# Two head groups scored from unsplit q and k, matmuls without a reader in the attention-only steps, and another order of the prologue

## The edit

It does five things. Head groups 0 and 1 of the first block are scored from q and k that aren't split: 16 rows of float32 to a head, moved by 4 transfers to each half of a group (`move_whole`), and the matmul reads them as float32 and not as fp32r. Before the first scores, 14 matmuls whose result nobody reads are issued, and three more in each step before 24 in which PE has no projection. In the prologue the input and the weights are split in smaller pieces, DVE makes the rotated halves straight into their target, and preparation of constants comes behind the rotations. The first three weight slots are split by POOL at steps 8, 13 and 18 and no longer at 4, 7 and 10; the other nine are split by DVE and no longer by POOL. Stores of q and k are issued at the head of a step, the rotations of later blocks on DVE stand behind the merge of scores in steps before 23, and one projection and one transposition of the first block use free banks.

```diff
+
+WHOLE = 2
+MOVES = 8
+
+WARM_FIRST, WARM_STEP = 14, 3
 
+RAW_STEP = (7, 12, 17) + tuple(FFN_AT + (4 * j - 6) // 3 for j in range(NRING, SLOTS))
 STEP_END = FFN_AT + 16 * NB + 1
...
+        def move_whole(eng, g, r):
 
             for j in range(2):
-                eng.dma_start(qk_s[0][lo:lo + 16, 0, j].bitcast(F32), q).then_inc(qk_in[0], 16)
-                eng.dma_start(qk_s[0][lo + 32:lo + 48, 0, j].bitcast(F32), qk_lo[at:at + HALF].bitcast(F32)).then_inc(qk_in[0], 16)
-                eng.dma_start(qk_s[0][lo + 16:lo + 32, 1, j].bitcast(F32),
-                              qk_lo[64 + at:64 + at + HALF].bitcast(F32)).then_inc(qk_in[0], 16)
+                at, lo = HALF * (GH * g + r + 2 * j), SLOT * r
+                for qk in range(2):
+                    eng.dma_start(qk_s[g][lo:lo + HD, qk, j].bitcast(F32),
+                                  half0[64 * qk + at:64 * qk + at + HALF]).then_inc(qk_in[g], 16)
...
+        def misc_bank(kind, b, n):
+
+            if b == 0 and n == 1 and kind in "PN":
+                return ps_ffn[0 if kind == "P" else 1]
+            return ps_misc
...
             sp.dma_start(wq_f[:, 0], wqkv[:, 0]).then_inc(wattn_in[0], 16)
-            sp.dma_start(xT_raw[:], xT[0]).then_inc(xT_in, 16)
+            for kc in range(KD):
+                sp.dma_start(xT_raw[:, kc], xT[0][:, kc]).then_inc(x0_in[kc], 16)
             sp.dma_start(wq_f[:, 1], wqkv[:, 1]).then_inc(wattn_in[1], 16)
-            for dst, src in ((cos_s, cos), (sin_s, sin), (bias_s, bias), (lower_f, lower), (upper_f, upper),
+            for dst, src in ((cos_s, cos), (sin_s, sin)):
+                sp.dma_start(dst[:], src).then_inc(turns_in, 16)
+            for dst, src in ((bias_s, bias), (lower_f, lower), (upper_f, upper),
                              (ident_s, ident), (s1_s, s1), (s2_s, s2), (sh1_s, sh1), (sh2_s, sh2), (s3_s, s3.broadcast_to([P, D]))):
                 sp.dma_start(dst[:], src).then_inc(const_in, 16)
...
-            sp.wait_ge(qk_high, 1)
-            first_group_high(sp, 0)
-            sp.wait_ge(qk_low, 1)
-            first_group_low(sp, 0)
+            sp.wait_ge(rope_sum, rotated(0, 0))
+            move_whole(sp, 0, 0)
             sp.wait_ge(first_done, 6)
             sp.dma_start(xT_raw[:], xT[1]).then_inc(xT_in, 16)
-            store_high(0, 0)
-            store_low(0, 0)
-            load_qk(0, 1)
+            for r in range(2):
+                move_whole(sp, 1, r)
             store_high(0, 1)
             store_low(0, 1)
             for T in range(STEP_END):
+                for hf in range(2):
+                    b = att_block(T, QK_B[hf] + 3)
+                    if b is not None and b > 0:
+                        store_high(b, hf)
+                        store_low(b, hf)
...
-                for hf in range(2):
-                    b = att_block(T, QK_B[hf] + 3)
-                    if b is not None and b > 0:
-                        store_high(b, hf)
-                    b = att_block(T, QK_B[hf] + 4)
-                    if b is not None and b > 0:
-                        store_low(b, hf)
...
+                        q, k = src[rows, 0, j, i * P:(i + 1) * P], src[rows, 1, j, k0:k0 + 2 * P]
+                        if g < WHOLE:
+                            q, k = q.bitcast(F32), k.bitcast(F32)
+                        mm = pe.matmul(ps_score[r][:, j * 2 * P:(j + 1) * 2 * P], q, k, start=True, stop=True)
                         if j == 1:
                             mm.then_inc(score_done, 1)
 
...
+            pe.wait_ge(x0_split, 1)
+            pe.wait_ge(wattn_split, 1)
+            for hf, second, kind in ((0, 0, "A"), (0, 1, "B"), (1, 0, "A")):
+                project_qk(ps_first[kind, hf], hf, second, 0)
+            pe.wait_ge(x0_split, 2)
+            pe.wait_ge(wattn_split, 2)
+            for second, kind in enumerate("AB"):
+                project_qk(ps_first[kind, 0], 0, second, 1).then_inc(first_done, 1)
+            project_qk(ps_first["A", 1], 1, 0, 1).then_inc(first_done, 1)
             for kc in range(KD):
-                pe.wait_ge(wattn_split, kc + 1)
-                for second, kind in enumerate("AB"):
-                    mm = project_qk(ps_first[kind, 0], 0, second, kc)
-                    if kc == KD - 1:
-                        mm.then_inc(first_done, 1)
-            for second, kind in enumerate("AB"):
-                for kc in range(KD):
-                    mm = project_qk(ps_first[kind, 1], 1, second, kc)
-                mm.then_inc(first_done, 1)
                 mm.then_inc(first_done, 1)
             pe.wait_ge(const_in, 16 * N_CONST)
             pe.wait_ge(zero_set, 6)
+            warm(ps_score[0], wq_hi[:, 0, 0:P], wq_hi[:, 1, 0:TB], WARM_FIRST)
+            pe.wait_ge(rope_read, 4)
 
             for T in range(STEP_END):
...
                     misc(*use)
                 late = misc_uses(T, False)
+                if T < FFN_AT and not late and not misc_uses(T, True):
+                    warm(ps_ffn[2], wq_hi[:, 0, 0:P], wq_hi[:, 1, 0:TB], WARM_STEP)
...
 
-                n = 2 * b + hf
-                act.wait_ge(rope_sum, n + 1)
-                if b > 0:
-                    act.wait_ge(qk_out, QK_STORES * n)
-                dst = half1_hi if n == 1 else qk_hi
...
             act.activation(wq_hi[:, 0], wq_f[:, 0], ACT.Copy).then_inc(wattn_hi, 1)
-            act.wait_ge(xT_in, 16)
-            act.activation(xT_hi[:], xT_raw[:], ACT.Copy).then_inc(xT_hi_ready, 1)
+            for kc in range(KD):
+                act.wait_ge(x0_in[kc], 16)
+                act.activation(xT_hi[:, kc], xT_raw[:, kc], ACT.Copy).then_inc(x0_hi, 1)
             act.wait_ge(wattn_in[1], 16)
-            act.activation(wq_hi[:, 1], wq_f[:, 1], ACT.Copy).then_inc(wattn_hi, 1)
-            qk_top(0, 0)
-            act.wait_ge(qk_high, 1)
-            first_group_high(act, 1)
-            act.wait_ge(qk_low, 1)
-            first_group_low(act, 1)
+            for cols in (slice(0, 2 * D), slice(2 * D, 3 * D)):
+                act.activation(wq_hi[:, 1, cols], wq_f[:, 1, cols], ACT.Copy).then_inc(wattn_hi, 1)
+            act.wait_ge(rope_sum, rotated(0, 0))
+            move_whole(act, 0, 1)
             qk_top(0, 1)
             for pair in range(2):
                 act.wait_ge(first_done, 5 + pair)
@@ -1181,26 +1197,28 @@
...
                     copy_scores(T)
+                if 1 <= T < STEPS * NB + 1:
+                    exponentials(T - 1)
...
                 for m in HIGH_STEP.get(f, ()):
                     if b is not None:
                         h0_top(b, m)
...
 
             dve.wait_ge(wattn_hi, 1)
             dve.tensor_tensor(wq_lo[:, 0], wq_f[:, 0], wq_hi[:, 0].bitcast(F32), ALU.subtract).then_inc(wattn_split, 1)
-            dve.wait_ge(xT_hi_ready, 1)
-            dve.tensor_tensor(xT_lo[:], xT_raw[:], xT_hi[:].bitcast(F32), ALU.subtract).then_inc(xT_ready, 1)
-            dve.wait_ge(wattn_hi, 2)
-            dve.tensor_tensor(wq_lo[:, 1], wq_f[:, 1], wq_hi[:, 1].bitcast(F32), ALU.subtract).then_inc(wattn_split, 1)
+            for kc in range(KD):
+                dve.wait_ge(x0_hi, kc + 1)
+                dve.tensor_tensor(xT_lo[:, kc], xT_raw[:, kc], xT_hi[:, kc].bitcast(F32),
+                                  ALU.subtract).then_inc(x0_split, 1)
+            for part, cols in enumerate((slice(0, 2 * D), slice(2 * D, 3 * D))):
+                dve.wait_ge(wattn_hi, part + 2)
+                                  ALU.subtract).then_inc(wattn_split, 1)
+            dve.wait_ge(turns_in, 32)
+
+            def first_rotate(hf, dst):
+
+                first, second = ps_first["A", hf], ps_first["B", hf]
+                dve.wait_ge(first_done, 2 * hf + 1)
+                if hf == 1:
+                    dve.wait_ge(rope_sum, 1)
+                dve.tensor_tensor(rope_p[:, 0, :], first[:, :], cos_s[:], ALU.mult)
+                dve.tensor_tensor(rope_q[:, 1, :], first[:, :], sin_s[:], ALU.mult).then_inc(rope_read, 1)
+                dve.wait_ge(first_done, 2 * hf + 2)
+                dve.tensor_tensor(rope_q[:, 0, :], second[:, :], sin_s[:], ALU.mult)
+                dve.tensor_tensor(rope_p[:, 1, :], second[:, :], cos_s[:], ALU.mult).then_inc(rope_read, 1)
+                dve.wait_ge(rope_read, 2 * hf + 2)
+                dve.tensor_tensor(dst[:, 0, :], rope_p[:, 0, :], rope_q[:, 0, :], ALU.subtract)
+                dve.tensor_tensor(dst[:, 1, :], rope_p[:, 1, :], rope_q[:, 1, :], ALU.add).then_inc(rope_sum, 1)
...
+
+            first_rotate(0, half0)
+            first_rotate(1, rope_p)
             dve.wait_ge(const_in, 16 * N_CONST)
-            dve.memset(neg_half[:], -0.5).then_inc(const_set, 1)
-            dve.tensor_scalar(s1_half[:], s1_s[:], 0.5, None, ALU.mult).then_inc(const_set, 1)
-            dve.wait_ge(const_set, 2)
-            dve.tensor_tensor(s12_half[:], s1_half[:], s2_s[:], ALU.mult).then_inc(const_set, 1)
-            def first_rotate(hf):
-
```

(152 more changed lines are left out.)

36 lines of the change are left out of this document (18 added, 18 removed).

## The program it belongs to

```python
qkv = x @ Wqkv                                   # x: (8, 512, 256)
q, k, v = jnp.split(qkv, 3, axis=-1)             # 16 heads of 16
q, k = _apply_rope(q, k)
allowed = (dist <= 0) & (dist >= -(w - 1))       # w = 128
scores = jnp.einsum('bhqd,bhkd->bhqk', q, k) / jnp.sqrt(jnp.float32(d))
weights = jax.nn.softmax(jnp.where(allowed, scores, -jnp.inf), axis=-1)
out = jnp.einsum('bhqk,bhkd->bhqd', weights, v)
x = _layernorm(x + out @ Wout)
h = silu((x @ w1.T) * s1) * ((x @ w2.T) * s2)    # 256 -> 1024
h = gelu((h @ h1.T) * sh1)                       # 1024 -> 1024
h = gelu((h @ h2.T) * sh2)                       # 1024 -> 1024
x = _layernorm(x + (h @ w3.T) * s3)              # 1024 -> 256
```

## Baseline

| what | value |
|---|---|
| time before, median of 3 runs | 1311.42 us (1309.05 to 1312.45) |
| profiled execution: its own time | 1305.13 us |
| profiled execution: span of the trace | 1303.3 us |
| PE busy | 1247.2 us (96%) |
| DVE busy | 801.5 us (61%) |
| ACT busy | 646.5 us (50%) |
| POOL busy | 535.3 us (41%) |
| mean granted clock of PE | 0.973 of full speed |

### Its profile

How to read it: one execution, slowest core, us unless ns; L and a number is a source line. 1 busy time by engine, 2 the same in 40 slices (tenths; PEclk the granted TensorE clock), 3 DMA queues, 4 the chain that set the end, 5 groups by cost and what they waited for, 6 DMA issues and landing times.

```text
span 1303.3 us, 21529 instructions
## 1 busy us (share of the span) xinstructions
PE 1247.2 (96%) x7140; PEld 988.3 (76%) x7140; DVE 801.5 (61%) x1498; ACT 646.5 (50%) x1857; POOL 535.3 (41%) x549
## 2 busy tenths in 40 slices
PE   5678999999999999999999999999999999999997
PEld 3445768777777777777777777788888888888886
DVE  5778745764765774775684672417767557557554
ACT  3665654643554564455364462247484373364332
POOL 2553765442452353353254571228734204204201
PEclk8768999999999999999999999999999999999999
DMA  5874599588578579579669977788895674674521
GB/s 142 249 204 97 158 304 314 186 254 272 192 209 296 192 205 307 173 208 300 214 183 311 316 281 250 282 290 309 280 407 169 207 275 157 205 272 159 178 97 49
DMA packets 111134, 298.32 MB, mean 229 GB/s; under 512 B 13552, under 2 KB 22384, under 8 KB 110896
## 3 DMA queue, kind: packets, MB, share of 16 engines
q1 hardware_dynamic: 110736, 296.55, 69.4%
q10 hardware_dynamic: 288, 0.39, 0.1%
HBM read 206.72 MB, written 81.00 MB: 221 GB/s over the span
## 4 chain that ended last, share of the span: by engine, by line
PE 88%; DMA 3%; POOL 3%; SPq 2%; ACT 2%; DVE 1%; issue 1%; ACTq 0%; DVEq 0%; POOLq 0%
PE bank L852 39%; PE bank L985 23%; PE bank L919 7%; PE bank L776 5%; PE bank L789 4%; PE bank L762 4%; PE bank L687 3%; PE bank L707 2%; PE bank L696 1%; POOL ring_lo L1604 1%; DMA ring_raw<-in_wffn 1%; DMA qk_d<-qk_lo 1%; PE bank L746 1%; DMA xT_raw<-in_xT 1%; ACT prob L1038 1%
## 5 line engine op out<-in xcount | busy, mean ns | idle before, releaser
L985 PE MATMUL bank<-op_hi,wc 128*128 128x512 f32 x880 | 281.4, 390 | 0.0
L1631 POOL TENSOR_TENSOR prob<-prob,inv 128x512 f32<-128x512 f32 x128 | 133.0, 1041 | 193.6 <-DVE inv L1299 193.6
L852 PE MATMUL bank<-h_hi,ring_hi 128*128 128x512 f32 x512 | 207.1, 405 | 3.3 <-POOL ring_lo L1604 2.9
L852 PE MATMUL bank<-h_hi,ring_lo 128*128 128x512 f32 x512 | 201.2, 393 | 0.0
L852 PE MATMUL bank<-h_lo,ring_hi 128*128 128x512 f32 x512 | 199.9, 390 | 0.0
L1038 ACT ACTIVATE prob<-merged_s,low 128x128 f32<-128x128 f32 x512 | 198.4, 398 | 0.2 <-DVE low L1279 0.2
L985 PEld LDWEIGHTS bank<-op_hi,wc 128*128 128x128 f32 x880 | 165.5, 188 | 33.4
L1028 ACT ACTIVATE merged_s<-bank 128x256 f32<-128x256 f32 x192 | 63.1, 381 | 253.5 <-PE bank L762 253.3
L985 PE MATMUL bank<-op_lo,wc 128*128 128x512 f32 x440 | 171.9, 391 | 0.0
L1275 DVE COPY_PREDICATED merged_s<-take_s,bank 128x256 f32<-128x256 uint8 x192 | 74.0, 439 | 89.8 <-ACT merged_s L1028 88.5
L1371 DVE TENSOR_TENSOR op_lo<-r,op_hi 128x512 fp32r<-128x512 f32 x112 | 96.7, 868 | 50.1 <-ACT op_hi L1117 49.9
(11 more groups left out here) (135 smaller groups left out, 2487.1 us busy)
## 6 DMA issues: line engine op xcount, KB each, us to landing
ring_hi<-w_hi_d SPq DMA_DIRECT2D x84, 512.0 KB, 5.3
ring_lo<-w_lo_d SPq DMA_DIRECT2D x84, 512.0 KB, 6.5
wc<-wc_d SPq DMA_DIRECT2D x84, 512.0 KB, 3.6
qk_s<-qk_d SPq DMA_DIRECT2D x124, 192.0 KB, 4.9
h_d<-h_s SPq DMA_DIRECT2D x64, 256.0 KB, 5.7
r<-h_d SPq DMA_DIRECT2D x64, 256.0 KB, 5.7
qk_d<-qk_hi SPq DMA_DIRECT2D x28, 512.0 KB, 6.6
wc_d<-wc SPq DMA_DIRECT2D x28, 512.0 KB, 5.3
```

The source lines that it names most:

```text
L852: mm = pe.matmul(acc[:, :], w, a, start=(first and n == 0), stop=(last and n == 2))
L985: mm = pe.matmul(ps_tile[m][:, :], wt, a, start=(o in OPENS and kk == 0 and n == 0), stop=(kk == QK - 1 and n == 2), skip_group_check=True)
L1631: pool.tensor_tensor(p[:], p[:], inv[T % 2][:].unsqueeze(2).broadcast_to([P, GH, P]), ALU.mult).then_inc(prob_ready, 1)
```

## Measured

Faster: a run takes 0.58% less time than it did.

| what | before | after |
|---|---|---|
| median, 8 runs of each | 1310.25 us | 1301.70 us |
| lowest to highest | 1306.99 to 1312.45 us | 1300.06 to 1305.34 us |
| ratio to before, 95% interval | | 0.9942 (0.9926 to 0.9957) |
| profiled execution, its own time | 1305.13 us | 1304.43 us |
| span of the trace | 1303.3 us | 1302.6 us |

The change made the kernel 8.55 us faster (1310.25 - 1301.70). The forecast was 16.4 us, from 1311.4 to 1295 us: the right side, and half the size. The profiled execution of before lies under the range of its eight runs and that of after near the top of its own, so their spans differ by only 0.7 us; the traces are used here for where time went, and the medians for how much.

What follows compares the result with a forecast made beforehand. PE was taken to bound the feed-forward pieces from 126.5 us, DVE the 24 steps before. 6.7 us before the first scores plus 10 us from the steps made 16.7 us, giving 1295 us, range 1285 to 1307 us.

Steps and rivals of the forecast that it cites:

- nearly nothing more behind 126 us: Feed-forward pieces from 126.5 us: PE 96% busy, its work left alone, so the gain is only their earlier start.
- the price of the float32 scores: Unsplit scores in the 24 steps: several passes, mostly hidden behind DVE, nothing in the sum; 19 us if four times slower.
- The prologue: Before the first scores at 27.0 us: dropped ACT conversion 1.07 us plus fewer SP issues about 5.6 us, together 6.7 us.
- The 24 attention-only steps: 27.0 to 126.5 us: 99.5 us against 81 us packed on DVE; half of 18.7 us of waits, 10 us, counted as gain.
- The added matmuls: Before and in the steps: 14 fit under the transfer; the added ones lift PE's low clock, counted within the 10 us.
- The weight slots: In the 24 steps: a 5.9 us wait for a weight load, which now comes later, among the 18.7 us of waits.
- The sum: Whole kernel: 6.7 us before the first scores plus 10 us from the 24 steps, 16.7 us earlier.
- The feared slowdown: Score steps: float32 passes add 19 us and added matmuls 5 us, ending at about 1318 us; slower by over 0.3% at 0.06.

## Afterwards

### Why the prediction was right on the side and wrong by half on the size

**The main cause.** The change holds two effects of opposite sign. The earlier start, the higher clock and the later weight slots are worth 18.05 us together: with v staged ahead of the exponentials again, and all else of the change kept, the kernel took 1291.58 us against 1309.63 us. One line order that came with them takes 9.5 us back: ACT stages v (copies it out of the bank of PE's results) behind the exponentials of its step, and the product with the output weights, which needs the bank that v stands in, waits 1.6 us in block after block. Six such waits make 9.8 us in the trace, and behind two of them PE's clock fell as well. Put alone into the kernel before, the same reordering made it 11.2 us slower. What is left, 8.55 us, is the measured outcome.

**The steps that failed** are two. The first is the one that said of the feed-forward steps that the change leaves PE's work there alone, and hence "nearly nothing more behind 126 us". PE's work was left alone, but not the order on ACT that frees its bank. PE was saturated there, with waits of 1.3 us in all from 240 to 830 us, so any wait that the change makes goes into the total undiminished. The reordering stood in the diff, and the question that would have found it is who reads the bank next: v's staging falls in the same step as the output projection. The second is the 10 us that the forecast took from the 24 steps before; the trace shows 2.0 us. It took the price of the float32 scores to be mostly hidden behind DVE and put none of it into the sum; with these scores read as fp32r the steps took 10.7 us less than before in the trace.

**Where luck comes in.** In the traces the first feed-forward piece came 9.7 us earlier, and by the medians the kernel gained 8.55 us. Set side by side, these leave a net near nothing behind that piece, but not for the reason given: the reordering took 9.5 us, and a gain that the forecast hadn't counted gave nearly as much. The traces show a part of that gain between 126 and 236 us. The kernel before waits 4.3 us there for POOL's split of weights, and its clock is 0.83 from 120 to 140 us and 0.91 from 180 to 200 us; with v staged first the changed kernel waits 2.3 us for the split, and the clock is 1.00 in both stretches. Its lead grows from 10.1 us at the first piece to 14.6 us at the seventeenth.

**The prologue: right.** The forecast had the first scores 6.7 us earlier, by a dropped conversion and fewer issues; they came 7.66 us earlier. With the prologue, the unsplit scores and the 14 matmuls ahead of the first scores alone, the kernel was 6.0 us faster.

**The 24 attention-only steps: mis-sized.** The forecast took 10 us from them, half of what they were above a DVE that is always busy; they gave 2.0 us in the trace. From 20 to 40 us PE was busy for all 20.00 us, at a clock of 0.74, and the chain of waits stays on PE until 37.3 us, so PE and not DVE set the pace there. One of the waits for v falls into these steps (1.6 us). The unsplit scores took 1.13 to 2.15 us for a step where the split ones took 0.50 to 1.12 us. With these scores read as fp32r the first feed-forward piece came 8.6 us earlier in the trace (the steps took 88.8 us against 99.45 us before), though the median fell by only 3.3 us. The sentence that the score loop would hide most of this behind DVE was thus wrong for the steps in the trace; for the total it isn't settled.

**The added matmuls: the sign right, the weight too small.** They were to lift the clock and were counted within the 10 us. Without them the kernel lost 7.6 of its 8.55 us, and the clock from 40 to 60 us was 0.57 and not 0.92.

**The weight slots: a part seen.** The forecast counted a transfer of 5.9 us that moves off the chain. With the slots as before, the whole gain was gone (9.3 us). The traces show 6.5 us of it by the seventeenth feed-forward piece: 2.3 us at the first, the rest by waits for the split and a lower clock behind it.

**The sum.** The forecast of 16.7 us lies near the 18.05 us without the reordering, but partly by luck: there, too, the first feed-forward piece came only 10.1 us earlier in the trace, not 16.7 us, and the rest came from behind it, where the forecast had counted nothing.

**The feared slowdown** by float32 scores, to 1318 us, didn't come: four tiles rose by a factor of 2.3 at full clock and not 4, and with the added matmuls the steps were still 2.0 us shorter than before. That DVE's work absorbed a part of the rise isn't shown.

### What to carry to other kernels

When a diff reorders a side engine's program, ask for each moved instruction which buffer it frees and for whom; where the main engine is saturated, a wait of 1.6 us in one block after another counts in full, however idle the side engine is. Matmuls that nobody reads can pay in a stretch where the matrix engine is not the limit, if the trace shows it at its low clock there; take them out and compare the granted clock and the start of the next stage. A net gain is no proof that each part gains: here one line order, undone, doubled it.

### What the runs showed of the hardware that was not expected

PE's clock fell to the lower of its two levels, 1.2 GHz, while PE was busy without a pause. Windows of PE alone in the kernel after (span, busy time, clock, DMA share, GB/s):

```profile
21.00:22.00 1.00, 1.00 (x8) 1.00 0.45 84
22.00:23.00 1.00, 1.00 (x8) 0.89 0.41 66
23.00:24.00 1.00, 1.00 (x5) 0.50 0.26 37
```

From 20 to 23 us it ran the 16-row float32 scores and the added matmuls, and the clock then stayed at 0.50 until 33 us. With the same scores as fp32r it was still at 1.00 from 23 to 26 us, although PE was less busy there:

```profile
23.00:24.00 1.00, 1.00 (x6) 1.00 0.33 45
24.00:25.00 1.00, 0.44 (x4) 1.00 0.38 68
```

But the float32 form by itself is not the cause. With v staged first, where the prologue, the float32 scores and the added matmuls are the same as after the change, the clock was at 1.00 until 27 us as well:

```profile
26.00:27.00 1.00, 1.00 (x7) 1.00 0.99 201
```

With the weight slots as before it fell at 25 us. So with the same program on PE up to there the fall came at different times, and what decides it stays open. A wait for v sometimes had the clock fall behind it too: around 411 us PE did nothing for 1.6 us, and the clock from 400 to 420 us was 0.91, while it was 1.00 around the wait at 308 us.
